# Two widths instead of four for the gate and up products of a 64-expert layer, and row tiles loaded and sent by need

## The chip, the cores and the metric

The kernel runs on one core of one Trainium2 chip. The metric is the device time of one execution in microseconds (us); lower is better. Times of several executions are compared by their median.

## The reference

Sixteen batches of 128 rows with 256 features pass a cross-attention block and then a mixture-of-experts feed-forward block, each with a layer norm ahead and a gated residual behind. Only the experts matter here:

```python
scores = jax.nn.softmax(x @ gate_w.T, axis=-1)
topk_w, topk_idx = jax.lax.top_k(scores, 6)
...
buf = jnp.zeros((E, C, D), x.dtype).at[se, pos_c].add(jnp.where(valid[:, None], x[st], jnp.zeros((), x.dtype)))
g = jnp.einsum('ecd,efd->ecf', buf, w_gate)
u = jnp.einsum('ecd,efd->ecf', buf, w_up)
eo = jnp.einsum('ecf,edf->ecd', jax.nn.silu(g) * u, w_down)
gathered = eo[se, pos_c] * (sw * valid.astype(sw.dtype))[:, None]
y = jnp.zeros_like(x).at[st].add(gathered).reshape(B, S, D)
return y + _shared_swiglu(hidden_states, sh_gate, sh_up, sh_down)
```

There are 2048 rows, 64 experts, 6 choices a row, 176 hidden features and room for 384 rows an expert (three tiles of 128). The routing of the reference's own inputs gives each expert between 105 and 338 rows, 192 on average. By number of rows the experts fall into these classes:

| rows of the expert | experts | which |
|---|---|---|
| up to 128 | 6 | 10, 19, 39, 47, 54, 61 |
| 129 to 160 | 18 | among them 55, 59, 62, 63 |
| 161 to 192 | 10 | among them 58 |
| 193 to 224 | 12 | among them 0, 53 |
| 225 to 256 | 9 | among them 56, 57 |
| over 256 | 9 | 5, 14, 17, 20, 26, 43, 51, 52, 60 |

## The kernel before, in words

The first half (attention, shared experts, routing) ends at about 335 us of the span. In it, rows with their expert numbers and weights are scattered into a buffer in device memory (`xbuf`, 384 slots an expert), and VectorE counts the rows of each expert (`counts`, L1257). For the semaphores of the result sends it also needs how many tiles each expert will send: TensorE sums over earlier experts of the same parity (L939, L940) one tile, a second tile, and a third where `over2` (L1258) says that the expert has more than 256 rows.

Then one loop over the 64 experts runs on all engines at once:

- SyncE (SP) loads, for each expert, the first two tiles of rows (L348), the third tile (L351), and the weights (L364, L366). `load_x` runs four experts ahead and waits until TensorE has turned the rows of the expert whose buffer it takes; `load_weights` runs three ahead and waits until an earlier expert's down product is done. For experts 0 to 15 the third tile is always loaded, from 16 on (`LATE`) only where the expert has over 256 rows; SP reads the counts into registers for that, four at a time (L291).
- TensorE (PE) handles expert e in the order: turn the rows of e + 1 (`turn_rows`, L875), gate and up products of e (`gate_up`, L954), down product of e - 1 (`down`, L988 and L992). `gate_up` takes the rows as the moving side, so that its cost goes with the number of columns. It has four widths for the first two tiles, 160, 192, 224 and 256 columns (`SIZES`, chosen by nested branches at L970 to L982), and 128 columns more for a third tile. `down` works in whole tiles and always does two.
- VectorE copies the turned rows out of PSUM (L1222), multiplies silu(gate) by up (L1282 to L1286) and picks out weights and home rows two experts ahead (`select`, L1231 to L1236). ScalarE computes silu (L653, L656) and scales the results of the down product into one of four result buffers `yo` (`leave`, L646).
- GpSimd (POOL) sends the results: one indirect DMA a tile (L495) that adds 128 rows to one of two arrays in device memory, experts of even number to one and of odd number to the other. Ahead of expert e it waits (`hold`, L513) until everything of expert e - 2 has landed, since two sends into one array must not overlap. The landing of e - 2 also frees a result buffer for ScalarE (`y_through`). Two tiles are always sent, a third where there are over 256 rows (branch at L503). Home rows of empty slots lie outside the array, so they move nothing.

When all sends have landed, both arrays are loaded and added to the rows, and the output is stored (L1292 to L1294, from about 646 us).

`load_values` reads four counts into registers of an engine; the branches compare these registers.

Of the kernel before, what the change touches and what calls it, by code (L numbers as in the profile page):

```python
# [30 lines left out]
ALU = mybir.AluOpType  # L31
# [3 lines left out]
P = 128  # L35
# [5 lines left out]
TILES = CAP // P  # L41
# [13 lines left out]
NS = 8  # L55
AHEAD = 4
FILL = 2
LATE = 16
SIZES = (5 * P // 4, 3 * P // 2, 7 * P // 4)
F1 = F - P  # L60
U1 = 64
GUW = 2 * P + U1 + F1
# [16 lines left out]
def program(nc, x, ctx_in, gates, consts, wkcq0, wkcq1, wqr0, wqr1, wkr, wq, wkv, wo, gw, shgu, shd, shd2, ew, ew2, out):  # L79
    cols, const_width = const_columns()  # L80
    with ExitStack() as stack:
# [73 lines left out]
        x2T = sb("x2T", [P, 2, DCH, P])  # L155

        counts, y_count = (sb(n, [1, E + 2], U16) for n in ("counts", "y_count"))
        over2 = sb("over2", [P, P])
        neg1 = sb("neg1", [P, 1])
        pexp = sb("pexp", [P, E])  # L160
        psumx = sb("psumx", [P, 1])
# [141 lines left out]
        @block.sync  # L303
        def _(sp):

            halves = [slice(r * H // 2, (r + 1) * H // 2) for r in range(2)]
            quarters = [slice(k * B // 4, (k + 1) * B // 4) for k in range(4)]

            def load_rows(k):
                sp.dma_start(x_all[:, quarters[k], :], x[:, quarters[k], :]).then_inc(ld[f"x{k}"], 16)  # L310

            def load_heads(r):
                for dst, src in ((w_qr0, wqr0), (w_q0, wkcq0), (w_qr1[0:DCQ - P], wqr1), (w_q1[0:DCQ - P], wkcq1)):
                    sp.dma_start(dst[:, halves[r], :], src[:, halves[r], :]).then_inc(ld[f"heads{r}"], 16)

            def load_queries(r):
                sp.dma_start(w_q[:, halves[r], :], wq[:, halves[r], :]).then_inc(ld[f"q{r}"], 16)

            load_rows(0)
            load_heads(0)  # L320
            sp.dma_start(w_kr[:, :, :], wkr).then_inc(ld["kr"], 16)
            load_heads(1)
            load_rows(1)
            load_queries(0)
            load_rows(2)
            load_queries(1)
            load_rows(3)
            for name, dst, src in (("gate", w_gate, gw), ("kv", w_kv, wkv), ("o", w_o, wo)):
                sp.dma_start(dst[:, :, :], src).then_inc(ld[name], 16)
            sp.dma_start(w_sgu[:, :, :], shgu).then_inc(ld["sh"], 16)  # L330
            sp.dma_start(w_sd[:, :, :], shd).then_inc(ld["sh"], 16)
            sp.dma_start(w_sd2[:, :], shd2).then_inc(ld["sh"], 16)

            sp.wait_ge(init_ready, 3)
            slots_of = xbuf.rearrange("(p t f) w -> p t f w", p=P, f=FILL)
            part = SLOTS // P // FILL // 4
            for k in range(4):
                sp.dma_start(slots_of[:, k * part:(k + 1) * part, :, :],
                             empty[:, :, :].unsqueeze(1).broadcast_to([P, part, FILL, RW])).then_inc(init_done, 16)
            for q in range(2):  # L340
                sp.dma_start(y2[q].rearrange("(p r) d -> p r d", p=P), zrow[:, :].unsqueeze(1).broadcast_to([P, N // P, D])).then_inc(homes_clear, 16)

            def load_x(e, third):

                rows = xbuf[e * CAP:(e + 1) * CAP, :].rearrange("(j p) w -> p j w", p=P)
                wait(sp, xt_done, e - 3)
                wait(sp, picked_ready, 2 * (e - 3))
                sp.dma_start(X[e % 4][:, 0:2, :], rows[:, 0:2, :]).then_inc(x_loaded[e % 4], 16)  # L348

                def load_third():  # L350
                    sp.dma_start(X[e % 4][:, 2:3, :], rows[:, 2:3, :]).then_inc(x_loaded[e % 4], 16)  # L351

                if third is None:
                    load_third()
                else:
                    with sp.If(third):
                        load_third()
                    with sp.Else():
                        sp.sem_inc(x_loaded[e % 4], 16)

            def load_weights(e):
                q = e % 4
                wait(sp, dn_done, e - 3)
                sp.dma_start(w_e[q], ew[e, :, :]).then_inc(we_loaded[q], 16)  # L364
                for r in range(2):
                    sp.dma_start(w_e2[q][r * U1:r * U1 + F1, :], ew2[e, :, :]).then_inc(we_loaded[q], 16)  # L366

            for q in range(NX):
                sp.wait_ge(scattered[q], 16 * TOPK * B // NX)
            sp.wait_ge(out_done, B)  # L370
            for e in range(4):
                load_x(e, None)
            rows = {}
            sp.wait_ge(sgu_done, 3 * N // SG)
            sp.wait_ge(padding_ready, 2)
            for e in range(3):
                load_weights(e)
            for c in range(E):
                if c + 4 < E:
                    if c + 4 >= LATE and c % 4 == 0:  # L380
                        if c + 4 == LATE:
                            sp.wait_ge(counts_ready, 1)
                        rows = load_values(sp, counts, c + 4, c + 8)
                    load_x(c + 4, rows[c + 4] > 2 * P if c + 4 >= LATE else None)
                if c + 3 < E:
                    load_weights(c + 3)

            sp.wait_ge(all_landed, 1)
            for b in range(0, B, 2):
                load_both(sp, b)  # L390
            for b in range(0, B, 2):
                store_out(sp, b)
            sp.wait_ge(out_stored, 16 * B)
# [3 lines left out]
        def _(pool):  # L397
# [94 lines left out]
            def results_leave(e, rows):  # L492

                def leave(j):
                    pool.indirect_dma_start(  # L495
                        y2[e % 2], bass.IndirectOffsetOnAxis(ap=home[:, e % NS, j:j + 1], axis=0),
                        yo[e % 4][:, j, :], None, bounds_check=N - 1, oob_is_err=False, compute_op=ALU.add).then_inc(y_landed[e % 2], 16)

                pool.wait_ge(home_of_slot_ready, e + 1)
                pool.wait_ge(yo_ready, e + 1)  # L500
                leave(0)
                leave(1)
                with pool.If(rows > 2 * P):  # L503
                    leave(2)

            pool.wait_ge(homes_clear, 32)
            pool.wait_ge(counts_ready, 2)
# [160 lines left out]
        def _(pe):  # L668
# [265 lines left out]
            pe.matmul(count_ps[1], cum[:, :], const["ones"], start=True, stop=True).then_inc(counted, 1)  # L934
            shared_up(2)

            pe.wait_ge(over_ready, 1)
            for k in range(2):
                pe.matmul(count_ps[2], const["ones"], const["same_turn"], start=(k == 0), stop=False)  # L939
            pe.matmul(count_ps[2], over2[:, :], const["same_turn"], start=False, stop=True).then_inc(counted, 1)  # L940
            shared_down(1)
            shared_up(3)
            shared_down(2)
            pe.wait_ge(counts_ready, 1)

            def gate_up(e, n):

                w = w_e[e % 4][:, 0:DCH * GUW].rearrange("p (c f) -> p c f", c=DCH)
                pe.wait_ge(we_loaded[e % 4], 48 * (e // 4 + 1))
                pe.wait_ge(xt_ready, 2 * e + 2)  # L950

                def part(ps, a, b, lo, hi):
                    for d in range(DCH):
                        mm = pe.matmul(ps[:, lo:hi], w[:, d, a:b], XT[e % 2][:, d, lo:hi], start=(d == 0), stop=(d == DCH - 1))  # L954
                    return mm

                def parts(lo, hi):
                    wait(pe, sg_ready, 2 * e - 1)
                    g = part(gps, 0, P, lo, hi)
                    wait(pe, h_ready, 3 * e - 2)  # L960
                    part(ups, P, 2 * P, lo, hi)
                    wait(pe, h_ready, 3 * e)
                    return g, part(cps[0:GUW - 2 * P, :], 2 * P, GUW, lo, hi)

                def common(hi):
                    g, last = parts(0, hi)
                    g.then_inc(g_done, 1)
                    last.then_inc(gu_done, 1)

                with pe.If(n > SIZES[1]):  # L970
                    with pe.If(n > SIZES[2]):
                        with pe.If(n > 2 * P):
                            parts(2 * P, CAP)
                        common(2 * P)
                    with pe.Else():
                        common(SIZES[2])
                with pe.Else():
                    with pe.If(n > SIZES[0]):
                        common(SIZES[1])
                    with pe.Else():  # L980
                        common(SIZES[0])

            def down(e, third):

# [26 lines left out]
            for e in range(E + 1):  # L1011
                if e + 1 < E:
                    turn_rows(e + 1, rows[e + 1] > 2 * P)
                if e < E:
                    gate_up(e, rows[e])
                if (e + 2) % AHEAD == 0 and e + 2 < E:
                    rows = {k: n for k, n in rows.items() if k >= e - 1} | load_values(pe, counts, e + 2, e + 2 + AHEAD)
                if e >= 1:
# [4 lines left out]
        def _(dve):  # L1023
# [231 lines left out]

            dve.wait_ge(counted, 1)
            dve.tensor_copy(counts[:, :], count_ps[0][0:1, 0:E + 2]).then_inc(counts_ready, 1)  # L1257
            dve.tensor_scalar(over2[:, :], count_ps[1], float(2 * P), None, ALU.is_gt).then_inc(over_ready, 1)  # L1258
            shared_hidden(2)
            dve.wait_ge(counted, 2)  # L1260
# [98 lines left out]
```

## Time and profile before

| | us |
|---|---|
| median of 3 runs | 667.98 |
| lowest and highest of the 3 | 667.35, 675.3 |
| the profiled execution | 669.82 |
| its span | 668.0 |

The profile is that of the profiled execution: its span runs from the first instruction to the last, and 1.8 us of its time lie around it. Experts run from about 336 us to 646 us of the span. The granted TensorE clock over the whole span is 0.966 of full speed. Busy shares over the span are 89% for PE, 67% for VectorE (DVE), 50% for ScalarE (ACT) and 56% for POOL.

### The profile page before, as it was taken

Reading aid. Unit: us, or ns where it says so; the run is one execution under the profiler, and the core shown is the slowest. Engines: PE = TensorE matmul, PEld = TensorE weight load, DVE = VectorE, ACT = ScalarE, POOL = GpSimd, SP = SyncE. Lnnn points to the kernel's source line nnn. Section 1 sums busy time; section 2 is a strip of 40 time slices with the busy share of each in tenths; the row PEclk is TensorE's granted clock in tenths of the full one; section 3 lists DMA queues with packets and bytes.
Section 4 is the critical chain, followed back from the end, with each engine's and each line's share of the span. In section 5 each row is a group of like instructions: output and inputs, shape, how many; then the busy total and the mean of one; then the engine's idle time right before and its main releaser. Section 6 shows DMA issues by size and latency. Waiting matters only on the chain.

```text
span 668.0 us, 13137 instructions
## 1 busy us (share of the span) xinstructions
PE 595.2 (89%) x4156; PEld 483.1 (72%) x4156; DVE 450.0 (67%) x1199; ACT 333.7 (50%) x1005; POOL 373.1 (56%) x321
## 2 busy tenths in 40 slices
PE   2687999999999999989999999999999998999800
PEld 1574688878888887668877888777787777878600
DVE  2654688899988898874565675566677666465406
ACT  1246487777777778452234443444554444344500
POOL 4640111666566665875026667766676677775850
PEclk9798999999999999999989999999999999999955
DMA  9999999811211211223649999999999999799649
GB/s 272 414 351 329 315 339 327 284 66 73 69 51 57 72 69 60 85 93 118 208 127 259 265 278 215 240 213 254 248 252 259 259 227 263 172 264 236 95 87 318
DMA packets 89121, 136.64 MB, mean 205 GB/s; under 512 B 14816, under 2 KB 63040, under 8 KB 88640
## 3 DMA queue, kind: packets, MB, share of 16 engines
q1 hardware_dynamic: 60800, 105.19, 49.9%
q0 software_dynamic: 24336, 26.11, 20.4%
q10 hardware_dynamic: 3888, 4.04, 1.8%
q8 instruction: 62, 1.02, 0.6%
q14 instruction: 35, 0.29, 0.1%
HBM read 75.98 MB, written 64.65 MB: 211 GB/s over the span
## 4 chain that ended last, share of the span: by engine, by line
PE 65%; DMA 11%; issue 8%; DVE 6%; POOL 5%; ACT 2%; POOLq 1%; SPq 1%; DVEq 0%
PE SC L954 14%; PE A L757 8%; DMA y<-yo_all,home 8%; PE bank L805 6%; PE A L988 6%; PE SC L774 5%; PE A L793 5%; PE A L992 4%; PE bank L875 4%; PE SC L780 4%; POOL y L495 3%; PE SC L897 3%; PE A L912 3%; DMA x_all<-x 2%; POOL xbuf L457 1%
## 5 line engine op out<-in xcount | busy, mean ns | idle before, releaser
L495 POOL DMA_INDIRECT y<-yo_all,home x137 | 211.2, 1542 | 122.1 <-issue 57.4
L954 PE MATMUL SC<-xnT_all,w_o 128*128 128x160 f32 (+9 forms) x876 | 157.0, 331 | 0.0
L954 PEld LDWEIGHTS SC<-xnT_all,w_o 128*128 128x128 f32 (+1 forms) x876 | 136.3, 187 | 6.8 <-issue 0.6
L646 ACT ACTIVATE yo_all<-A,chosen 128x256 f32<-128x256 f32 x192 | 76.9, 471 | 89.6 <-PE A L992 70.3
L457 POOL DMA_INDIRECT xbuf<-xrow,slot_row x96 | 95.6, 996 | 27.8 <-issue 27.2
L575 ACT ACTIVATE probs<-SC,negmax 128x128 f32<-128x128 f32 x256 | 90.0, 386 | 13.7 <-DVE negmax L1084 13.6
L1282 DVE TENSOR_TENSOR kvT_all<-xnT_all,SC 128x384 f32<-128x384 f32 x64 | 35.5, 554 | 84.0 <-PE SC L954 77.0
L988 PE MATMUL A<-w_o,kvT_all 128*128 128x256 f32 x274 | 72.5, 384 | 3.9 <-ACT yo_all L646 3.8
L1222 DVE COPY xnT_all<-bank 128x384 f32<-128x384 f32 x128 | 65.4, 552 | 14.5 <-PE bank L875 12.6
L757 PE MATMUL A<-xnT_all,fused 128*128 128x128 f32 x512 | 59.9, 275 | 0.8 <-DVE fused L1052 0.8
L439 POOL TENSOR_SCALAR veps<-mv 128x1 f32<-128x1 f32 x16 | 4.7, 295 | 97.8 <-DVE mv L1095 97.8
L757 PEld LDWEIGHTS A<-xnT_all,fused 128*128 128x128 f32 x512 | 58.5, 192 | 1.1 <-DVE fused L1052 1.0
L988 PEld LDWEIGHTS A<-w_o,kvT_all 128*128 128x128 f32 x274 | 49.4, 190 | 13.1 <-issue 5.4
L575 ACT ACTIVATION_READ_ACCUMULATOR probs<-SC,negmax 128x1 f32 x256 | 57.8, 226 | 0.0
L656 ACT ACTIVATE xnT_all<-SC 48x384 f32<-48x384 f32 x64 | 30.9, 483 | 53.7 <-PE SC L954 53.7
L992 PE MATMUL A<-t,qT 64*128 64x256 f32 x274 | 51.2, 428 | 0.0
L774 PEld LDWEIGHTS SC<-kvT_all,qT 64*128 64x128 f32 x512 | 31.2, 188 | 26.4 <-issue 25.1
L1084 DVE TENSOR_REDUCE negmax<-SC 128x8 f32<-128x1024 f32 x32 | 38.9, 1219 | 15.6 <-PE SC L774 15.6
L653 ACT ACTIVATE xnT_all<-SC 128x384 f32<-128x384 f32 x64 | 31.4, 491 | 29.7 <-PE SC L954 27.5
L875 PE MATMUL bank<-cst,fused 128*128 128x128 f32 x274 | 43.9, 285 | 1.7 <-issue 1.7
L875 PEld LDWEIGHTS bank<-cst,fused 128*128 128x128 f32 x274 | 29.0, 141 | 22.2 <-issue 22.1
L1111 DVE TENSOR_TENSOR probs<-probs,rsum 128x1024 f32<-128x1024 f32 x32 | 39.2, 1225 | 1.1
(157 smaller groups left out, 996.1 us busy)
## 6 DMA issues: line engine op xcount, KB each, us to landing
w_o<-ew SPq DMA_DIRECT2D x64, 496.0 KB
xbuf<-empty SPq DMA_DIRECT2D x4, 6576.0 KB, 53.0
fused<-xbuf SPq DMA_DIRECT2D x64, 274.0 KB, 4.4
t<-ew SPq DMA_DIRECT2D x128, 48.0 KB
y<-zrow SPq DMA_DIRECT2D x2, 2048.0 KB, 31.7
fused<-xbuf SPq DMA_DIRECT2D x23, 137.0 KB, 4.1
y<-yo_all,home POOLq DMA_INDIRECT x137
x_all<-x SPq DMA_DIRECT2D x4, 512.0 KB, 13.4
```

The source lines that it names most:

```text
L457: pool.indirect_dma_start(xbuf, bass.IndirectOffsetOnAxis(ap=slot_row[:, b % NX, k:k + 1], axis=0), xrow[:, b % NX, :], None, bounds_check ...
L495: pool.indirect_dma_start(y2[e % 2], bass.IndirectOffsetOnAxis(ap=home[:, e % NS, j:j + 1], axis=0), yo[e % 4][:, j, :], None, bounds_chec ...
L575: ins = act.activation(probs[:, g, n * P:(n + 1) * P], SC[g][:, n * P:(n + 1) * P], ACT.Exp, bias=negmax[:, q, h:h + 1], accum_out=sums[:, ...
L646: ins = act.activation(yo[e % 4][:, j, :], yps(j), ACT.Copy, scale=chosen[:, e % NS, 0, j:j + 1])
L757: mm = pe.matmul(A[:, a * P:(a + 1) * P], WA[:, d, a * P:(a + 1) * P], xnT_all[:, d, b * P:(b + 1) * P], start=(d == 0), stop=(d == DCH - 1))
L774: mm = pe.matmul(SC[g][:, head(a, r)], qT[rows, g * HH // 2 + a, :], kvT_all[rows, b * P:(b + 1) * P], start=True, stop=True)
L805: mm = pe.matmul(out_ps, cT_parts[x][:, a, :], WO_parts[k][:, a, :], start=((k, x, a) == (0, 0, 0)), stop=((k, x, a) == (*PARTS[-1], HC - 1)))
L875: tile = lambda d, j: pe.transpose(xt_ps[d][:, j * P:(j + 1) * P], X[e % 4][:, j, d * P:(d + 1) * P], ident)
L954: mm = pe.matmul(ps[:, lo:hi], w[:, d, a:b], XT[e % 2][:, d, lo:hi], start=(d == 0), stop=(d == DCH - 1))
L988: pe.matmul(yps(j), h0[q][:, j * P:(j + 1) * P], w_e[e % 4][:, DCH * GUW:EW], start=True, stop=False)
L992: return pe.matmul(yps(j), h1[q][half, at:at + P], w_e2[e % 4][half, :], start=False, stop=True)
L1222: dve.tensor_copy(XT[e % 2][:, d, :], xt_ps[d]).then_inc(xt_ready, 1)
```

## The change

`gate_up` keeps two widths, 192 columns for up to 192 rows and 256 for more. So experts of up to 160 rows now do 192 columns, those of 193 to 224 rows do 256, and the others do what they did. The third tile's part stands ahead in a branch of its own.

SP decides by the count from expert 4 on whether to load a third tile; the first four experts load it always. It reads counts three times more, for experts 4 to 7, 8 to 11 and 12 to 15.

POOL sends the second tile only where the expert has more than 128 rows. That takes one send from each of six experts and puts a branch ahead of every second send. The sums for the semaphores follow: VectorE makes `over1` beside `over2`, and one of TensorE's two sums with ones becomes a sum with `over1`.

```diff
-LATE = 16
-SIZES = (5 * P // 4, 3 * P // 2, 7 * P // 4)
+SHORT = 3 * P // 2
...
-                    if c + 4 >= LATE and c % 4 == 0:
-                        if c + 4 == LATE:
+                    if c % 4 == 0:
+                        if c == 0:
                             sp.wait_ge(counts_ready, 1)
                         rows = load_values(sp, counts, c + 4, c + 8)
-                    load_x(c + 4, rows[c + 4] > 2 * P if c + 4 >= LATE else None)
+                    load_x(c + 4, rows[c + 4] > 2 * P)
...
                 leave(0)
-                leave(1)
-                with pool.If(rows > 2 * P):
-                    leave(2)
+                for j in range(1, TILES):
+                    with pool.If(rows > j * P):
+                        leave(j)
...
-            pe.wait_ge(over_ready, 1)
-            for k in range(2):
-                pe.matmul(count_ps[2], const["ones"], const["same_turn"], start=(k == 0), stop=False)
+            pe.wait_ge(over_ready, 2)
+            pe.matmul(count_ps[2], const["ones"], const["same_turn"], start=True, stop=False)
+            pe.matmul(count_ps[2], over1[:, :], const["same_turn"], start=False, stop=False)
...
+                with pe.If(third):
+                    parts(2 * P, CAP)
+
                 def common(hi):
                     g, last = parts(0, hi)
                     g.then_inc(g_done, 1)
                     last.then_inc(gu_done, 1)
 
-                with pe.If(n > SIZES[1]):
-                    with pe.If(n > SIZES[2]):
-                        with pe.If(n > 2 * P):
-                            parts(2 * P, CAP)
-                        common(2 * P)
-                    with pe.Else():
-                        common(SIZES[2])
+                with pe.If(long):
+                    common(2 * P)
                 with pe.Else():
-                    with pe.If(n > SIZES[0]):
-                        common(SIZES[1])
-                    with pe.Else():
-                        common(SIZES[0])
+                    common(SHORT)
...
-                    gate_up(e, rows[e])
+                    gate_up(e, rows[e] > 2 * P, rows[e] > SHORT)
...
+            dve.tensor_scalar(over1[:, :], count_ps[1], float(P), None, ALU.is_gt).then_inc(over_ready, 1)
             dve.tensor_scalar(over2[:, :], count_ps[1], float(2 * P), None, ALU.is_gt).then_inc(over_ready, 1)
```

The first place is PE at one expert's `gate_up`, before the change. Ahead of these rows stand the branches and arms for a third tile, for 256 and for 224 columns; the last number of a row is the number of columns, and x4 are the gate and up products, x2 the rest of both.

```order
L975 UNCONDITIONAL_BRANCH
L978 COMPARE_AND_BRANCH
L954 MATMUL SC<-xnT_all,w_o 128x192 x4
L954 MATMUL SC<-xnT_all,w_o 112x192 x2
L978 UNCONDITIONAL_BRANCH
L954 MATMUL SC<-xnT_all,w_o 128x160 x4
L954 MATMUL SC<-xnT_all,w_o 112x160 x2
L980 UNCONDITIONAL_BRANCH
```

The same place with the change has these arms and no others.

```order
L963 COMPARE_AND_BRANCH
L952 MATMUL SC<-xnT_all,w_o 128x128 x4
L952 MATMUL SC<-xnT_all,w_o 112x128 x2
L963 UNCONDITIONAL_BRANCH
L971 COMPARE_AND_BRANCH
L952 MATMUL SC<-xnT_all,w_o 128x256 x4
L952 MATMUL SC<-xnT_all,w_o 112x256 x2
L971 UNCONDITIONAL_BRANCH
L952 MATMUL SC<-xnT_all,w_o 128x192 x4
L952 MATMUL SC<-xnT_all,w_o 112x192 x2
L973 UNCONDITIONAL_BRANCH
```

The arms of 160 and 224 columns are gone, and the third tile's arm is no longer nested.

The second place is POOL at the sends of two experts, before the change.

```order
L495 DMA y_1<-yo_all,home 2048x256 x2
L503 COMPARE_AND_BRANCH
L495 DMA y_1<-yo_all,home 2048x256
L503 UNCONDITIONAL_BRANCH
L495 DMA y_0<-yo_all,home 2048x256 x2
L503 COMPARE_AND_BRANCH
L495 DMA y_0<-yo_all,home 2048x256
L503 UNCONDITIONAL_BRANCH
```

And one expert's sends with the change.

```order
L493 DMA y_0<-yo_all,home 2048x256
L501 COMPARE_AND_BRANCH
L493 DMA y_0<-yo_all,home 2048x256
L501 UNCONDITIONAL_BRANCH
L501 COMPARE_AND_BRANCH
L493 DMA y_0<-yo_all,home 2048x256
L501 UNCONDITIONAL_BRANCH
```

The second send has moved behind a branch of its own.

## Rows read from the trace of the kernel before

**Rows 1.** Chain of work that ended last, shares of the span, from the page.
```profile
PE 65%; DMA 11%; issue 8%; DVE 6%; POOL 5%; ACT 2%; POOLq 1%; SPq 1%; DVEq 0%
```

**Rows 2.** Stretches: us, then busy us of PE, PEld, DVE, ACT, POOL; clock; DMA.
```profile
520.00:550.00 30.00, 29.50 (x174) 22.73 (x173) 19.05 (x58) 13.27 (x33) 21.61 (x15) 1.00 0.95 237
550.00:580.00 30.00, 28.00 (x168) 22.75 (x168) 17.07 (x52) 12.70 (x30) 22.81 (x15) 1.00 0.96 242
...
632.00:645.00 13.00, 1.57 (x8) 0.78 (x7) 0.00 (x0) 1.20 (x3) 10.80 (x7) 0.68 0.42 44
```

**Rows 3.** Groups of instructions, 290 to 660 us: shapes xcount, busy us, mean ns, idle.
```profile
L495 POOL DMA_INDIRECT y<-yo_all,home x137 | 211.2, 1542 | 122.1 <-issue 57.4 <-ACT yo_all L646 47.0 <-DVE home L1236 13.7
...
L954 PE MATMUL SC<-xnT_all,w_o 128*128 128x256 f32 x144 | 34.1, 379 | 0.0
...
L954 PE MATMUL SC<-xnT_all,w_o 128*128 128x160 f32 x192 | 30.2, 300 | 0.0
...
L954 PE MATMUL SC<-xnT_all,w_o 128*128 128x224 f32 x96 | 21.6, 371 | 0.0
...
L954 PE MATMUL SC<-xnT_all,w_o 128*128 128x192 f32 x80 | 14.7, 326 | 0.0
```

**Rows 4.** The chain in order of time: start us, us, what (gate and up products).
```profile
344.94 1.95 PE SC L954 x12
...
353.23 2.59 PE SC L954 x12
...
363.90 2.27 PE SC L954 x12
...
369.52 1.63 PE SC L954 x12
```

**Rows 5.** Waits, 335 to 640 us: us in total, times, longest.
```profile
ACT yo_all L646 <- POOLq L513: 9.9, 5, 3.8
...
PE A L988 <- ACT yo_all L646: 3.8, 3, 2.0
```

**Rows 6.** Waits of SP's queue, 320 to 640 us.
```profile
SPq L364 <- PE A L992: 122.0, 59, 6.2
```

**Rows 7.** Timeline of POOL: start, us, what, idle before and what ended it.
```profile
427.94 1.54 POOL L495 DMA_INDIRECT y<-yo_all,home  x1 [0.91 <-ACT yo_all L646]
...
481.87 1.54 POOL L495 DMA_INDIRECT y<-yo_all,home  x1 [3.27 <-issue]
...
585.02 1.54 POOL L495 DMA_INDIRECT y<-yo_all,home  x1 [0.30 <-issue]
...
628.53 1.54 POOL L495 DMA_INDIRECT y<-yo_all,home  x1 [0.30 <-ACT yo_all L646]
```

**Rows 8.** Timeline of ACT: the results of experts 17, 51, 60 and 63.
```profile
425.89 1.20 ACT L646 ACTIVATE yo_all<-A,chosen 128x256 f32<-128x256 f32 x3 [2.28 <-PE A L992]
...
582.10 1.20 ACT L646 ACTIVATE yo_all<-A,chosen 128x256 f32<-128x256 f32 x3 [2.28 <-PE A L992]
...
623.45 1.20 ACT L646 ACTIVATE yo_all<-A,chosen 128x256 f32<-128x256 f32 x3 [2.28 <-PE A L992]
...
633.61 1.20 ACT L646 ACTIVATE yo_all<-A,chosen 128x256 f32<-128x256 f32 x3 [1.93 <-PE A L992]
```

**Rows 9.** The chain in order of time: sends from their start to their landing.
```profile
490.31 6.36 DMA y<-yo_all,home
...
643.32 3.12 DMA y<-yo_all,home
```

**Rows 10.** Timeline of PE, the two longest stops between experts.
```profile
561.94 1.10 PE L988 MATMUL A<-w_o,kvT_all 128*128 128x256 f32 x4 [2.00 <-ACT yo_all L646]
...
631.83 1.10 PE L988 MATMUL A<-w_o,kvT_all 128*128 128x256 f32 x4 [1.39 <-ACT yo_all L646]
```

**Rows 11.** Timeline of DVE around the counts.
```profile
302.80 0.27 DVE L1258 TENSOR_SCALAR over<-bank 128x128 f32<-128x128 f32 x1
305.40 0.69 DVE L1207 TENSOR_TENSOR probs<-probs,SC 128x512 f32<-128x512 f32 x1 [2.33 <-issue]
```

More of the change, by code:

```diff
@@ L157, in program @@
         counts, y_count = (sb(n, [1, E + 2], U16) for n in ("counts", "y_count"))
-        over2 = sb("over2", [P, P])
+        over1, over2 = sb("over1", [P, P]), sb("over2", [P, P])
         neg1 = sb("neg1", [P, 1])
@@ L372, in _ @@
                 load_x(e, None)
-            rows = {}
             sp.wait_ge(sgu_done, 3 * N // SG)
@@ L944, in _, with gate_up @@
             pe.wait_ge(counts_ready, 1)
-            def gate_up(e, n):
+            def gate_up(e, third, long):
                 w = w_e[e % 4][:, 0:DCH * GUW].rearrange("p (c f) -> p c f", c=DCH)
```

## The prediction

> **What bounds the kernel now.** I read the page's chain first: PE has 65% of it, with DMA and POOL behind [rows 1]. A share over the span hides stages, so the table of stretches came next. Among the experts PE is busy nearly all the time: 29.50 of 30 us from 520, 28.00 from 550 [rows 2]. What it lacks there is mostly a wait for ACT, 3.8 us in three stops [rows 5, 10], and ACT in turn stood 9.9 us on POOL's go-ahead that a result buffer is free [rows 5]. So two engines run neck and neck: PE sets the pace, and POOL is close enough behind to stop it now and then.
>
> POOL's pace is not its busy time alone. A send keeps it 1.54 us and the next follows 0.30 later, so 1.84 apiece [rows 7]. In mid-stage a send needs 6.36 us from its start to its landing, at the very end 3.12 [rows 9], and an expert may not send before the expert two earlier has landed. The timelines show how far POOL is behind: the time from the end of ACT's scaling (start plus 1.20) to the expert's first send. At its smallest it is 427.94 - 427.09 = 0.85, for expert 17 [rows 7, 8]. For expert 51 it is 585.02 - 583.30 = 1.72, for expert 60 it is 628.53 - 624.65 = 3.88 [rows 7, 8]. So POOL's lag has grown and shrunk back before; what decides the end is PE's last result plus the lag at the end. PE's last result leaves ACT at 633.61 + 1.20 = 634.81 [rows 8], the last send lands at 643.32 + 3.12 = 646.44 [rows 9]: a tail of 11.63 us, in which PE works 1.57 of 13 us [rows 2]. Everything behind it (loads, additions, stores, 21.6 us to the span's end) waits for that landing and does not change.
>
> **PE: wider products.** The chain gives one expert's gate and up by width: 1.63 us at 160 columns, 1.95 at 192, 2.27 at 224, 2.59 at 256 [rows 4], so 0.32 for each 32 columns. The groups by shape give how many experts have which width, at 8 records an expert: 192/8 = 24 at 160, 80/8 = 10 at 192, 96/8 = 12 at 224 and 144/8 = 18 at 256 [rows 3]. The 24 and the 12 go up one step: 36 x 0.32 = 11.5 us more on PE, and PE has nothing to hide them under. The fewer branches give nothing back: these groups have 0.0 us idle ahead of them [rows 3], so the branches run while earlier matmuls do. The bounds of that term are 0 on both sides, as there is no idle time to remove and fewer branches cannot add any.
>
> **PE: stops that go.** The three stops sum to 3.8 us [rows 5]. The last, 1.39 us at 631.83, is the last expert waiting for ACT to empty the accumulator of the one before, with no other product left to put between [rows 10]; it stays. The other 2.4 us come from POOL's lag at its largest. With PE slower and POOL with less to send, that lag is shorter, and I take all 2.4 as gone (bounds 0 and 2.4). PE's last result so moves by 11.5 - 2.4 = 9.1 us, to 643.9.
>
> **POOL: six sends fewer.** 6 x 1.84 = 11.0 us less for POOL. In the middle this buys only slack, as PE is the later one; it counts in the tail. From expert 51 to 60 the lag of 3.88 shrinks by 0.87 (expert 51 falls to the smallest lag of 0.85, since PE comes later), by 5 x 0.32 = 1.6 (gate and up of 53, 54, 55, 59 and 61, all ahead of the result of 60) and by one send of expert 54, 1.84. Together 4.3, more than there is, so expert 60 goes out at once, at its result + 0.85. From there I count in us behind that result. Its three sends start at 0.85, 2.69, 4.53. Expert 61 has one send now (before, two), at 6.38. Results of 62 and 63 come at 7.7 and 10.8. Expert 62 sends when 60 has landed, 4.53 + 3.12, plus about 1 us until the send starts: 8.6 and 10.5. Expert 63 then sends at 12.3 and 14.1, landing at 17.3. The tail is 17.3 - 10.8 = 6.5 us in place of 11.63, 5.1 less. Bounds: with no lag at all, 0.85 + 1.84 + 3.12 = 5.8; with the lag of today, 11.6.
>
> **POOL: a branch ahead of each second send.** The third send of expert 60 stands behind such a branch today and follows after the same 0.30 us as any other, as POOL's queue reads the branch while the 1.54 us of the first send run. So it costs 0. The other bound is the one row where a send came late with no wait in the profile: 3.27 us at 481.87 [rows 7].
>
> **The rest.** `over1` is one more DVE operation like the 0.27 us at 302.80; DVE then sits idle 2.33 us [rows 11], which covers it. If that cover were gone it would delay the shared experts by 0.27. PE's wait for it comes a whole shared product later. SP drops ten third-tile loads of 137 KB (experts 4 to 15 without 5 and 14) and reads counts three times more. Both lie in a queue that waits 122 us in all for PE before weight loads [rows 6], and PE's products wait for no load, so both count 0. Queued behind a count read are the row load and the weight load of experts three or four ahead, with more than 8 us of slack. Fewer loads could speed landings early on, but POOL's lag falls back to 0.85 at expert 17 [rows 7], and what was won before is lost there.
>
> **Sum.** +11.5 - 2.4 - 5.1 = +4.0 us. The profiled execution would go from 669.82 to 673.8 (span 668.0 to 672.0). It lies 1.8 above the median of the three runs, so the forecast for a median is 667.98 + 4.0 = 672 us, 0.6% more. About 2% (13.4 us) is what a measurement of this kernel can tell from no change, so that counts as the same.
>
> **Rivals.** *POOL is the bound and the change is a gain.* If the chain of landings set the pace from expert 20 on, PE's wider products would fill time that it waits anyway, and experts 39, 47, 54 and 61 would take 4 x 1.84 = 7.4 us out: about 661. For it speaks the chain, which runs through landings from 490 on [rows 9]; against it PE's 29.50 of 30 busy us and the lag of 1.72 at expert 51. Chance 0.12.
>
> *The sends taken away save nothing in the tail.* An empty second send moves no rows, so its landing may never be what expert e + 2 waits for; and if the lag at expert 60 stays near 3.9, the tail stays at 11.6: 667.98 + 9.1 = 677. It decides if expert 60 goes out more than 3 us behind its result. Against it: PE arrives 1.6 us later by then in any case. Chance 0.15.
>
> *Slower through POOL's code.* With a branch more an expert, POOL's instruction list grows by half in the loop, and stops like the 3.27 us one may come oftener. Two of them among the last ten experts, with the wider products: 672 + 6.5 = 678.5; four would pass 2%. It decides only where the stop comes later than expert 52; earlier ones are absorbed. Chance 0.08. The Trainium skill (Runtime: NRT & Kernel Launch, Instruction fetch mechanics) says that a taken branch to code outside the fetched window stalls the engine until a fetch; the rows agree for one send and not for the many skipped third sends, after which the next send starts on time.
>
> *Only the widths act.* The sends could all be needed and the loads be hidden, and PE's stops could stay: +11.5 in all, 679.5. Chance 0.05.
>
> **How the numbers follow.** My forecast has 0.6, with its own range of 669 to 675 (tail from 5.8 to 9, stops from 0 to 2.4). The range 665 to 678 takes in most of the second rival and of the third, and the upper half of the first's. Over 2% slower (above 681.3) needs the widths in full and POOL stops behind them: 0.04. Over 2% faster (below 654.6) needs more than all six sends on the path: 0.01. The rest, 0.95, is within 2%.
>
> **What would show it.** Right: groups of 192 and 256 columns alone, 34 and 30 experts; 131 sends; no stop of PE above 0.5 us but the last; expert 60's first send within 1.5 us of its result; last ACT result about 9 us later and last landing about 4 us later. Wrong: PE stopping for ACT in the middle (POOL is the bound), gaps over 1 us between sends of one expert in the last ten experts, a tail near 11 us, or a span shorter than 668.0.

## The result and the profile after

| | us |
|---|---|
| before, median of 20 runs | 668.68 (666.69 to 675.3) |
| changed, median of 20 runs | 672.0 (667.85 to 677.37) |
| ratio | 1.0054, 95% interval 1.0032 to 1.0076 |
| changed, the profiled execution | 670.98 |
| its span | 669.2 |

The changed kernel takes 0.3 to 0.8% longer, which is under the 2% that a measurement of this kernel is held against: the forecast of 672 came out, and so did "within 2%". Its reason did only in part, as the experiments show. The profiled execution was forecast at 673.8 and took 670.98. First the profile.

The page of the changed kernel gives its span, the busy time of the engines, and the chain of work that ended last, as shares of the span.

```profile
span 669.2 us, 13179 instructions
...
PE 605.9 (91%) x4156; PEld 492.3 (74%) x4156; DVE 448.8 (67%) x1200; ACT 336.3 (50%) x1005; POOL 364.5 (54%) x315
...
PE 81%; DVE 5%; DMA 4%; issue 3%; ACT 2%; POOL 2%; SPq 2%; POOLq 0%
```

In [rows 1] PE had 65% of the chain and DMA 11%. Now it is 81% and 4%: among the experts the chain leaves PE only behind the result of expert 60, and before that it is PE without a break. That is a hint that the bound has changed, not only the amount of work.

The same stretches as in [rows 2], with the same columns:

```profile
520.00:550.00 30.00, 30.00 (x175) 24.32 (x174) 18.74 (x57) 14.07 (x33) 20.15 (x14) 1.00 0.95 236
550.00:580.00 30.00, 30.00 (x180) 24.27 (x179) 19.91 (x62) 14.62 (x34) 20.68 (x15) 1.00 0.97 250
632.00:645.00 13.00, 6.49 (x35) 4.28 (x33) 2.29 (x6) 4.60 (x12) 10.57 (x8) 0.98 0.44 46
```

PE's 29.50 and 28.00 us have become 30.00 and 30.00, and the third stretch, which held almost nothing but POOL's sends, now has PE at work in half of it.

The groups by shape, as in [rows 3]:

```profile
L493 POOL DMA_INDIRECT y<-yo_all,home x131 | 202.0, 1542 | 134.1 <-issue 63.0 <-DVE home L1229 42.5 <-ACT yo_all L644 23.5
...
L952 PE MATMUL SC<-xnT_all,w_o 128*128 128x256 f32 x240 | 58.2, 386 | 0.0
L952 PE MATMUL SC<-xnT_all,w_o 128*128 128x192 f32 x272 | 50.3, 327 | 0.0
```

At 8 records an expert that is 30 experts at 256 columns and 34 at 192, and 131 sends: the change does what it says.

The waits from 335 to 640 us, as in [rows 5]:

```profile
PE A L981 <- ACT yo_all L644: 1.4, 1, 1.4
ACT yo_all L644 <- POOLq L511: 1.0, 1, 1.0
```

Of PE's three stops one is left, and ACT's 9.9 us of waiting for POOL are 1.0. The stop that is left is the last expert's, 1.39 us, as in [rows 10]. The timeline of PE:

```profile
638.15 1.10 PE L981 MATMUL A<-w_o,kvT_all 128*128 128x256 f32 x4 [1.39 <-ACT yo_all L644]
```

The end, first by ACT's results of experts 0, 60 and 63 (timeline of ACT, as in [rows 8]):

```profile
343.00 1.20 ACT L644 ACTIVATE yo_all<-A,chosen 128x256 f32<-128x256 f32 x3 [1.02 <-PE A L985]
...
629.12 1.20 ACT L644 ACTIVATE yo_all<-A,chosen 128x256 f32<-128x256 f32 x3 [2.28 <-PE A L985]
...
639.93 1.20 ACT L644 ACTIVATE yo_all<-A,chosen 128x256 f32<-128x256 f32 x3 [1.93 <-PE A L985]
```

Then by POOL's sends: the first of expert 60, that of 61, the first of 62 and the two of 63 (timeline of POOL, as in [rows 7]):

```profile
631.16 1.54 POOL L493 DMA_INDIRECT y<-yo_all,home  x1 [1.64 <-ACT yo_all L644]
...
636.70 1.54 POOL L493 DMA_INDIRECT y<-yo_all,home  x1 [0.30 <-issue]
638.84 1.54 POOL L493 DMA_INDIRECT y<-yo_all,home  x1 [0.60 <-issue]
...
642.53 1.56 POOL L493 DMA_INDIRECT y<-yo_all,home  x1 [0.30 <-issue]
644.40 1.55 POOL L493 DMA_INDIRECT y<-yo_all,home  x1 [0.30 <-issue]
```

And by the last landing, from the chain in order of time, as in [rows 9] (the first row is a branch in POOL's queue, for below):

```profile
630.94 0.04 POOLq L501
...
644.40 3.05 DMA y<-yo_all,home
```

Two lengths carry everything below. One is from the first result to the last on ACT, each a start plus 1.20: 641.13 - 344.20 = 296.93 us. For the kernel before, the last result is at 634.81 [rows 8], and the first stands in its timeline of ACT as follows.

```profile
344.39 1.20 ACT L646 ACTIVATE yo_all<-A,chosen 128x256 f32<-128x256 f32 x3 [1.11 <-PE A L992]
```

So there it is 634.81 - 345.59 = 289.22 us. The other length is the tail, last result to last landing: 647.45 - 641.13 = 6.32 us, and 11.63 before. Results come 7.7 us later, the tail is 5.3 shorter, and 2.4 us are left. These two leave out how early the experts begin, which differs by up to 6 us between profiles (below). Here they begin 1.75 us earlier than before (333.74 and 335.49), so the spans differ by only 1.2 us.

### The profile page after: what moved, and what is told of

Read it like the earlier page. It is cut to its first block, busy times and chain, and to the rows that moved or that the text cites. A ratio compares the mean times of both kernels' runs of the same rounds, so it can differ in the third digit from the quotient of the medians.

```text
span 669.2 us, 13179 instructions
## 1 busy us (share of the span) xinstructions
PE 605.9 (91%) x4156; PEld 492.3 (74%) x4156; DVE 448.8 (67%) x1200; ACT 336.3 (50%) x1005; POOL 364.5 (54%) x315
## 4 chain that ended last, share of the span: by engine, by line
PE 81%; DVE 5%; DMA 4%; issue 3%; ACT 2%; POOL 2%; SPq 2%; POOLq 0%
PE SC L952 23%; PE A L981 9%; PE A L755 8%; PE A L985 7%; PE bank L803 6%; PE bank L873 6%; PE SC L772 5%; PE A L791 5%; PE SC L778 4%; PE SC L895 3%; PE A L910 3%; DMA x_all<-x 2%; POOL xbuf L455 1%; PE bank L830 1%; DMA both<-y 1%
## 5 line engine op out<-in xcount | busy, mean ns | idle before, releaser
L493 POOL DMA_INDIRECT y<-yo_all,home x131 | 202.0, 1542 | 134.1 <-issue 63.0
L952 PE MATMUL SC<-xnT_all,w_o 128*128 128x256 f32 (+5 forms) x876 | 168.6, 344 | 0.0
L952 PEld LDWEIGHTS SC<-xnT_all,w_o 128*128 128x128 f32 (+1 forms) x876 | 142.5, 187 | 10.3 <-issue 0.5
```

The lines of the kernel that those rows point to most:

```text
L493: pool.indirect_dma_start(y2[e % 2], bass.IndirectOffsetOnAxis(ap=home[:, e % NS, j:j + 1], axis=0), yo[e % 4][:, j, :], None, bounds_chec ...
```

## The experiments

Sums of the two lengths, worked out for each profile in the same way, and the times. The medians come from several chips; the ratio is to the kernel before on the same chip, so kernels are compared by it.

| kernel | first to last result | tail | sum | median | ratio, 95% |
|---|---|---|---|---|---|
| before | 289.22 | 11.63 | 300.85 | 668.68 | 1 |
| changed | 296.93 | 6.32 | 303.25 | 672.0 | 1.0032 to 1.0076 |
| changed_again | 296.94 | 6.38 | 303.32 | 671.57 | 1.0012 to 1.006 |
| widths_only | 296.82 | 8.43 | 305.25 | 673.18 | 1.0027 to 1.0081 |
| sends_only | 285.55 | 9.51 | 295.06 | 664.47 | 0.9896 to 0.9964 |
| branch_alone | 290.99 | 12.52 | 303.51 | 669.75 | 0.9958 to 1.0018 |
| one_width | 317.87 | 6.41 | 324.28 | 692.29 | 1.0293 to 1.0357 |
| loads_and_sends | 289.69 | 7.49 | 297.18 | 666.78 | 0.991 to 0.9972 |
| one_send | 285.54 | 4.57 | 290.11 | 657.91 | 0.9798 to 0.986 |
| one_send_two_widths | 296.82 | 4.62 | 301.44 | 670.1 | 0.996 to 1.0032 |
| six_buffers | 286.03 | 16.43 | 302.46 | 670.01 | 0.9964 to 1.0028 |
| needs_six_buffers | 285.55 | 11.84 | 297.39 | 666.07 | 0.9921 to 1.0003 |
| five_widths | 289.21 | 9.81 | 299.02 | 667.65 | 0.9947 to 1.0004 |
| five_widths_six_buffers | 284.04 | 11.60 | 295.64 | 664.12 | 0.9848 to 0.9951 |

**widths_only**: the two widths, nothing else.

```diff
-SIZES = (5 * P // 4, 3 * P // 2, 7 * P // 4)
+SHORT = 3 * P // 2
...
+                with pe.If(third):
+                    parts(2 * P, CAP)
...
+                with pe.If(long):
+                    common(2 * P)
                 with pe.Else():
+                    common(SHORT)
```

> The kernel before with two widths of gate and up (192, 256) and nothing else of the change: all second tiles are sent, third tiles loaded as before. Theory (PE sets the pace, POOL is second, the sends taken away shorten the end): PE's last result comes about 8 us later than in the kernel before, POOL has six sends more than in the changed kernel, two of them (experts 54 and 61) near the end, so the tail from PE's last result to the last landing is 8 to 9 us instead of 6.3; in all 5 to 6 us over the kernel before, ratio 1.008. Rival A (the sends taken away save nothing; the tail is short only because PE comes later): the same as the changed kernel, ratio 1.005. Rival B (POOL sets the pace): under 1.003.

Measured: 1.0054, the same ratio as the whole change. ACT's last result and the last landing:

```profile
645.48 1.21 ACT L646 ACTIVATE yo_all<-A,chosen 128x256 f32<-128x256 f32 x3 [1.93 <-PE A L987]
```
```profile
651.98 3.14 DMA y<-yo_all,home
```

The tail is 655.12 - 646.69 = 8.43, some 2.1 longer than in the changed kernel, and PE's stretch is as long as there. The one wait of PE for ACT that is left is the last expert's, 1.4 us. So the wider products alone already take PE's middle stops away and 3.2 us of the tail; the sends by need take 2.1 us of tail more, in the profiles alone. The ratio can't tell the theory (1.008) from rival A (1.005): its interval, 1.0027 to 1.0081, holds both.

**sends_only**: the sends by need, with the four widths of before.

```diff
-                leave(1)
-                with pool.If(rows > 2 * P):
-                    leave(2)
+                for j in range(1, TILES):
+                    with pool.If(rows > j * P):
+                        leave(j)
```

> The kernel before with second tiles sent by need and nothing else: four widths, third tiles loaded as before. Theory: PE's sum of products is as before, so only its stops for POOL (3.7 us in the trace of before, two thirds of them seen as stops) and the tail of 11.6 us can shrink; two sends of 1.84 us lie behind expert 52, where POOL's lag was 1.7: 2 to 5 us less, ratio 0.993 to 0.997. Rival A (sends taken away save nothing): ratio 1.000. Rival B (POOL sets the pace from expert 20 on): 4 x 1.84 = 7.4 us less, ratio 0.989.

Measured: 0.993, faster by 0.4 to 1.0%. Last result, last landing, and the waits:

```profile
629.37 1.21 ACT L646 ACTIVATE yo_all<-A,chosen 128x256 f32<-128x256 f32 x3 [1.93 <-PE A L992]
```
```profile
637.10 2.99 DMA y<-yo_all,home
```
```profile
ACT yo_all L646 <- POOLq L513: 3.4, 2, 2.1
PE A L988 <- ACT yo_all L646: 1.4, 1, 1.4
```

PE's middle stops are gone in this profile too, with no column added, and the tail is 640.09 - 630.58 = 9.51. The end comes 5.8 us sooner by the sums, 0.97 for each send left out, and 4.7 by the ratio. That is time won on POOL, but it doesn't yet decide what the bound is: the theory, with PE as the bound, expected 0.993 to 0.997, and the 0.989 of rival B lies just outside the interval (0.9896 to 0.9964).

**branch_alone**: a branch ahead of every second send, always taken to the send.

```diff
-                leave(1)
+                with pool.If(rows > P // 2):
+                    leave(1)
```

> The kernel before with a branch ahead of every second send that is always taken into the send (more than 64 rows, which each expert has): all sends stay. Theory: the branch is read while the first send runs, gaps between two sends of an expert stay at 0.30 us, ratio 1.000. Rival (POOL's longer code stops it): gaps like the 3.27 us one come oftener, 3 to 8 us more, ratio 1.005 to 1.012.

Measured: 0.9988, nothing. POOL's timeline at the two places where it stops, with no wait behind it, between two sends of one expert:

```profile
477.49 1.54 POOL L495 DMA_INDIRECT y<-yo_all,home  x1 [0.30 <-issue]
482.94 1.54 POOL L495 DMA_INDIRECT y<-yo_all,home  x1 [3.90 <-issue]
...
612.56 1.54 POOL L495 DMA_INDIRECT y<-yo_all,home  x1 [2.19 <-issue]
```

They stand at experts 27 and 55, as in the kernel before, where the first is the 3.27 us of [rows 7] and the second is this one:

```profile
610.55 1.54 POOL L495 DMA_INDIRECT y<-yo_all,home  x1 [2.26 <-issue]
```

The branches added no third. The profile's own sum is 2.7 us longer than before's, and ACT waits 21.4 us for POOL in it (9.9 before), but the times of 12 runs don't follow it.

**one_width**: the changed kernel with 256 columns for everyone.

```diff
-SHORT = 3 * P // 2
+SHORT = P // 2
```

> The changed kernel with one width, 256 columns, for all experts: 34 experts go from 192 to 256 columns, 34 x 0.64 = 21.8 us more on PE. Theory: PE sets the pace and POOL's lag is at its smallest, so all of it is seen, less at most 0.5 us of tail: 21 us over the changed kernel, 24 to 25 over the kernel before, ratio 1.037. Rival B (POOL sets the pace, PE's columns lie partly under its waits): under 15 us over the changed kernel, ratio under 1.028.

Measured: 692.29, ratio 1.0325 (1.0293 to 1.0357), between the 1.037 expected and the rival's 1.028, so neither came out. In the profile, first to last result is 317.87 us, 20.9 over the changed kernel, where 34 experts by 0.64 make 21.8, and the tail is 6.41: nearly all of it shows. By the ratios of the changed kernel, 1.0054 and 1.0036, it is 18 to 19 us.

**changed_again** and **loads_and_sends**: the changed kernel once more, and the sends and loads by need without the widths.

```diff
-LATE = 16
+LATE = 4
```

> The changed kernel as it is, beside the others of this group on one chip. Theory: tail of 6.3 us from PE's last result to the last landing, expert 60's first send 0.85 us behind its result, no stop of PE but the last: ratio 1.005. Set against the kernel with the two widths alone (tail 8.4 us there) it should be about 2 us less. Rival A (the sends taken away save nothing): the same as that kernel within 1 us from the start of the experts to the last landing.

> The kernel before with third tiles loaded by need from expert 4 on and second tiles sent by need, and its four widths kept. Theory: the loads are hidden, so it equals the kernel with the sends by need alone: ratio 0.993, PE without stops except the last, tail 9 to 10 us. Rival C (the third-tile loads lengthen landings, so that fewer loads shorten POOL's chain): 2 us or more below that kernel, ratio 0.990 or less, and a lag at experts 8 to 12 at least 1.5 us below the 3.9 to 6.8 of that kernel.

Measured: 1.0036, in line with the first 1.0054; and 0.9941 (0.991 to 0.9972) for loads and sends, beside 0.993 for the sends alone. The loads that fall away show no effect, to within the intervals. They were not tried by themselves. But the expectation of no stops and a tail of 9 to 10 us missed. The waits of loads_and_sends:

```profile
ACT yo_all L646 <- POOLq L513: 9.6, 4, 4.1
PE A L988 <- ACT yo_all L646: 3.7, 2, 2.3
```

A stop of 2.3 us is back on PE, and the tail is 7.49. This profiled execution, of 670.2 us, is the longest of its twelve. So the sends by need alone don't always take the stops away; in every profile with two widths they are gone.

**one_send** and **one_send_two_widths**: POOL without its second and third sends, with the four widths and with the two. This measures PE with POOL out of its way.

```diff
                 leave(0)
-                leave(1)
-                with pool.If(rows > 2 * P):
-                    leave(2)
```

> The kernel before in which POOL sends only the first tile of each expert: results of second and third tiles are left out of the sum, all products are still made. Theory (POOL costs the kernel before its stops of PE and a part of its tail, and nothing else): PE loses 3.7 us of stops, from the first to the last result 285.5 us as with the sends by need alone, and the tail falls to about 4 us (0.85 + 3.1): 11 us less than before, ratio 0.983. Rival B (POOL sets the pace of the experts): 20 us less or more, ratio under 0.972.

> First tiles sent alone (results of second and third tiles are left out of the sum), with the two widths of the change. With POOL out of the way the widths stand bare: from the first to the last result 35 x 0.32 = 11.2 us more than the 285.5 us of the four widths, 296.8; 11 to 12 us over the kernel with one send and four widths, ratio 1.000 to the kernel before. A rival (fewer branches give PE something back): under 10 us.

Measured: 657.91 (ratio 0.9798 to 0.986) and 670.1 (0.996 to 1.0032). First and last result on ACT, of one_send and then of one_send_two_widths:

```profile
345.58 1.21 ACT L643 ACTIVATE yo_all<-A,chosen 128x256 f32<-128x256 f32 x3 [1.12 <-PE A L987]
...
631.12 1.21 ACT L643 ACTIVATE yo_all<-A,chosen 128x256 f32<-128x256 f32 x3 [1.93 <-PE A L987]
```
```profile
346.67 1.20 ACT L643 ACTIVATE yo_all<-A,chosen 128x256 f32<-128x256 f32 x3 [1.02 <-PE A L982]
...
643.49 1.20 ACT L643 ACTIVATE yo_all<-A,chosen 128x256 f32<-128x256 f32 x3 [1.93 <-PE A L982]
```

631.12 - 345.58 = 285.54 and 643.49 - 346.67 = 296.82. The first is PE's bare pace with four widths, the very 285.55 of sends_only. The second is that with two, the 296.82 of widths_only. The difference is 11.28, and 35 experts by 0.32 make 11.2 (expert 0, the 36th, does its products ahead of the first result). The ratios, 0.9829 and 0.9996, lie 11.2 us apart as well. So the price of the widths is as it was worked out, and the branches that are gone give none of it back.

**five_widths**: loads and sends by need, with a fifth width of 128 for the six smallest experts.

```diff
+                    with pe.If(n > 128):
+                        common(160)
+                    with pe.Else():
+                        common(128)
```

> Loads and sends by need, and a fifth width of 128 columns for the six experts of up to 128 rows. Theory: PE has 6 x 0.32 = 1.9 us less, but POOL's lag is near the 8 to 9 us at which PE stops, so at most half of it is seen: ratio 0.990 to 0.993 to the kernel before, the same as with four widths within 1 us. Rival (PE alone sets the time): 1.9 us below the kernel with four widths and loads and sends by need.

Measured: 0.9975 (0.9947 to 1.0004), where 0.990 to 0.993 was expected. Less work for PE is not faster than loads and sends without it. Stops of 2.14 and 2.58 us stand on PE, and the stretch is 289.21.

**six_buffers**: the kernel before with six result buffers in place of four, so that ACT need not wait for a landing so soon.

```diff
-        yo_all = nc.alloc_sbuf_tensor_at("yo_all", [P, 4, TILES, D], F32, offset=sbuf_at["kv2"])
+        yo_all = nc.alloc_sbuf_tensor_at("yo_all", [P, 6, TILES, D], F32, offset=sbuf_at["kv2"])
...
-                wait(act, y_through, e - 3)
+                wait(act, y_through, e - 5)
```

> The kernel before with six result buffers in place of four, so that ScalarE, and PE behind it, may run two experts further ahead of POOL's landings; all else as before. New theory (in the kernel before POOL's chain of landings has the last word from expert 20 on, and PE's stops are only its echo): PE loses its stops, from the first to the last result 285.5 us in place of 289.2, and the tail grows by about as much, to 14 to 15 us: ratio 0.998 to 1.001. Theory of the prediction as it stands (PE sets the pace, its stops are lost time): the 2.4 to 3.7 us come off the total, ratio 0.994 to 0.996.

Measured: 0.9996. The waits, ACT's last result and the last landing:

```profile
ACT yo_all L646 <- POOLq L513: 1.0, 1, 1.0
...
PE A L988 <- ACT yo_all L646: 1.4, 1, 1.4
```
```profile
629.58 1.21 ACT L646 ACTIVATE yo_all<-A,chosen 128x256 f32<-128x256 f32 x3 [1.93 <-PE A L992]
```
```profile
644.24 2.98 DMA y<-yo_all,home
```

This run decides the question. The edit touches no send and no product. It takes PE's middle stops away, as the waits show, and PE's stretch falls from 289.22 to 286.03. If PE set the pace, the end would come some 3 us sooner with the tail of 11.6 unchanged, a ratio of 0.995. Instead the tail is 647.22 - 630.79 = 16.43, and the time is the same. What PE wins, it hands to the tail: the end of the kernel before belongs to POOL's chain of sends and landings.

POOL's timeline agrees. In the kernel before its last 13 sends follow one another without a break, through PE's last result at 634.81:

```profile
621.14 1.54 POOL L495 DMA_INDIRECT y<-yo_all,home  x1 [0.64 <-issue]
622.99 1.54 POOL L495 DMA_INDIRECT y<-yo_all,home  x1 [0.30 <-issue]
...
643.32 1.54 POOL L495 DMA_INDIRECT y<-yo_all,home  x1 [0.30 <-issue]
```

That is 22.18 us for 12 steps, 1.85 each. With six buffers it is the last 17 sends, from 614.67 to 644.24.

**needs_six_buffers** and **five_widths_six_buffers**: the six buffers with loads and sends by need, and with the fifth width as well.

> Four widths, loads and sends by need, six result buffers. New theory: with the sends fewer POOL's chain is shorter, and PE does not stop for it whatever the landings: the same as with four buffers where that had no stops, without its slow half: 662 to 665 us, ratio 0.990 to 0.993. Theory of the prediction: the same ratio as the sends by need alone, 0.993.

> As the one before it with a fifth width of 128 columns. New theory (POOL's chain has the last word): PE's last result comes 1.9 us earlier, the tail grows by as much, the time is the same within 1 us as with four widths and six buffers. Theory of the prediction (PE sets the pace): 1.9 us less.

Measured: 0.9962 (0.9921 to 1.0003) and 0.9899 (0.9848 to 0.9951). With sends by need in place the buffers bring nothing that can be told apart from sends_only at 0.993 or loads_and_sends at 0.9941. Beside loads_and_sends the profile shows what six_buffers did: PE's stretch is 4.1 us shorter, the tail 4.4 longer, and the sum the same. The last kernel is the fastest complete one, 664.12 us, 0.5 to 1.5% under the kernel before. Whether its fifth width is part of that stays open, since its interval overlaps with those of needs_six_buffers and sends_only. The new theory had the tail grow by the 1.5 us that PE wins; it went from 11.84 to 11.60, and the medians differ by 1.95 us, close to the 1.9 of the other theory. So this pair doesn't bear out that POOL has the last word once the sends go by need.

## Why the prediction came out, and where it was wrong

**The step that failed** is "PE sets the pace, and POOL is close enough behind to stop it now and then". In the kernel before it is the other way round: POOL's chain sets the end, and PE has time to spare. six_buffers shows the first (PE's stops gone, no gain), sends_only agrees with it (six sends fewer, 5.8 us sooner), and one_send shows the second (with POOL's work cut, 657.91). With that step falls "PE has nothing to hide them under": most of the wider products did go into PE's waiting. The prediction read 29.50 of 30 busy us and a small lag as the mark of the bound. It took the growth of the lag from 0.85 to 3.88 and the tail of 11.63 us as something at the end, when they were the mark of an engine that was falling behind. The lag of 1.72 at expert 51 was no sign that POOL had caught up. Worked out for every expert, the lag of the kernel before never falls under 1.65 after expert 20; in the changed kernel it is back at 0.84 at experts 25, 26, 51 and 60.

The sum came near the result all the same, as its tail was counted out send by send and so held POOL's backlog under another name. That both come to 672 is luck in part: +3.3 was measured on a base of 668.68, and +4.0 was forecast on one of 667.98. And none of the prediction's signs of being right could have shown the wrong bound, since all are read in the changed kernel.

One account fits the sums: the end is the later of two arrivals. PE's is its bare stretch plus the tail of one_width, 6.4, where POOL keeps up with PE: 285.55 + 6.4 = 292.0 with four widths, 296.82 + 6.4 = 303.2 with two. POOL's is read where PE is earlier: 300.85 with 137 sends (before), 295.06 with 131 (sends_only). Those four numbers give the changed kernel as the later of 303.2 and 295.1, where 303.25 was measured, and widths_only as the later of 303.2 and 300.9, where it was 305.25. That one is 2 us over; a reason may be that the two run so close there that POOL still holds up the last experts, which isn't shown. POOL's arrival itself moves between kernels with the same sends: 300.85 to 303.51 with 137 (before, six_buffers, branch_alone), 295.06 to 299.02 with 131 (the five profiles with four or five widths). So the account is good to 3 or 4 us, and the numbers drawn from it are estimates.

So the change costs PE 11.3 us, of which by this account the first 300.85 - 292.0 = 8.9, some 9 us, fill time that PE was waiting through, and 2.4 us are left over. The sends taken away are worth 0.7% by themselves, and beside the widths they are worth 2.1 us of tail: what made POOL faster was bought when POOL mattered little.

**Wider products, +11.5.** The price was right: 11.28 from the second result on, by the bare pair, and nothing back from the branches. That nothing would hide it was wrong.

**Stops that go, -2.4.** The mechanism was right, the size too small: PE's stretch before was 289.22 where its bare pace is 285.55, so 3.7 went. The stops listed as waits for ACT make up 2.4 of it; where the other 1.3 lay isn't shown by the rows. The two widths alone take them away.

**Tail, -5.1.** Measured -5.3, and here the working held send by send. It had, behind expert 60's result, sends at 0.85 and 6.38, the first of 62 at 8.6, those of 63 at 12.3 and 14.1, the last landing at 17.3. The rows above give 631.16 - 630.32 = 0.84, then 6.38, 8.52, 12.21, 14.08, and 647.45 - 630.32 = 17.13. It stands under "six sends fewer", but of the 4.3 us by which the lag falls its own terms gave 0.87 + 1.6 to PE coming later, and that held: widths_only has 8.43 without the sends by need, so 3.2 of the 5.3 come from PE being later and 2.1 from the sends.

**Sum, +4.0.** The sums of the table differ by +2.4, the stretch from the start of the experts (333.74 in the changed kernel, 335.49 before) to the last landing by 313.71 - 310.95 = +2.8, the medians by +3.3. The under-sized stops are most of what is missing.

**Branches and over1, 0.** branch_alone gives 0.9988 for the branch. In the changed kernel's chain a piece of such a branch in POOL's queue is 0.04 us, at 630.94, and POOL's sends of one expert still follow 0.30 us apart, but for one of expert 28. The "one row" for the other bound was not the only one: expert 55 has the 2.26 us shown above, in the same trace. The Trainium skill (Advanced Engine Details and Errata, Control Flow Timing) puts a compare-and-branch at about 108 ns. The piece measured here is shorter, and it decides; either figure lies under the 1.54 us of the send ahead. `over1` stands where it was expected, ahead of an idle stretch of DVE (its timeline, as in [rows 11]):

```profile
301.24 0.27 DVE L1252 TENSOR_SCALAR over<-bank 128x128 f32<-128x128 f32 x1
303.65 0.69 DVE L1200 TENSOR_TENSOR probs<-probs,SC 128x512 f32<-128x512 f32 x1 [2.13 <-issue]
```

**The rivals.** "POOL is the bound" named the right bound and the wrong outcome: it took PE's slack to be larger than the 11.3 us that the widths add, and it was 9. Its price for sends (1.84 each, 7.4 for four) came out as 0.97 each for six in sends_only, and less in the other profiles with 131 sends. It was given 0.12, and for what it says of the kernel before that was far too little. "The sends save nothing in the tail" fell: expert 60 went out 0.84 behind its result. "Slower through POOL's code" fell with branch_alone. Between the sends of one expert POOL does stop with no wait behind it, but once or twice in the whole stage; that they come from fetching instructions, as the rule cited there would have it, was argued and not shown. "Only the widths act" fell too in its figures, as the stops went in every kernel with two widths, but the ratio of widths_only, 1.0054, is that of the whole change.

## What to carry to other kernels

That an engine is busy 29.5 of 30 us did not make it the bound here. To find out, take its few stops away by something that touches nothing else (a deeper buffer), and see whether the end moves or the tail grows. A tail in which one engine works off a backlog, as POOL's 13 sends without a break, says that this engine arrived last. How much the other may slow down for nothing is about the difference of the two arrivals, here 9 us, and not the sum of the stops, 2.4. Before work is taken from one engine and added to another, that difference is the number to have; here the sends by need alone were worth 0.7%, and with the widths added the kernel was 0.4 to 0.5% slower than before.

## What the runs showed of the hardware

The experts begin between 333.5 and 339.8 us of the span in these profiles, up to 6 us apart, with nearly the same code ahead. That is as large as the effects here, and the reason why the two lengths above were used beside the times; its cause lies in the first half and was not looked for.

PE enters the experts behind a stop of 1.69 us. In the changed kernel its granted clock is 0.50 right behind it, the lower of the two levels (1.2 GHz), and in one_width, behind the same 1.69 us, it is 1.00. The table of stretches of the changed kernel and then of one_width:

```profile
334.00:337.00 3.00, 3.00 (x10) 2.49 (x9) 1.02 (x2) 0.49 (x1) 0.00 (x0) 0.50 0.36 91
```
```profile
334.60:337.60 3.00, 3.00 (x15) 2.47 (x16) 1.02 (x2) 0.49 (x1) 0.00 (x0) 1.00 0.38 96
```

The same 3 us hold 10 matmuls at the one level and 15 at the other. Eleven of the fourteen profiles show a clock of 0.50 to 0.65 over the 3 us behind that stop and three show 1.00 (one_width, changed_again, one_send_two_widths), so the stop alone does not decide it.

Stops of PE among the experts agree. Here are the down products behind one in loads_and_sends and one in five_widths:

```profile
565.03 2.04 PE L988 MATMUL A<-w_o,kvT_all 128*128 128x256 f32 x4 [2.29 <-ACT yo_all L646]
```
```profile
562.25 1.10 PE L990 MATMUL A<-w_o,kvT_all 128*128 128x256 f32 x4 [2.58 <-ACT yo_all L645]
```

Behind 2.29 us the granted clock was 0.50 and the same product took 2.04 us; behind 2.58 us it was 1.00 and it took 1.10.
